# Channel-major order in PSUM for the decay and drive of a selective scan (strided matmul operand and output)

### What is the reference?

```python
# layer 0: along rows and along columns, each in both directions, sequences of 48 tokens
def step(h, inp):                       # state h: [b, 192 channels, 16]
    xt, dt, Bt, Ct = inp
    A_bar = jnp.exp(dt[:, :, None] * A)                                # "decay"
    h = A_bar * h + dt[:, :, None] * Bt[:, None, :] * xt[:, :, None]   # "drive" is the second term
    y = jnp.einsum('bdn,bn->bd', h, Ct)
    return (h, y)
# layer 1: forward only, over all 2304 tokens of an image, A is [192, 16]
deltaA = jnp.exp(delta[..., None] * A)
deltaBu = (delta * u)[..., None] * Bp[:, :, None, :]
h = a_t * h + b_t
y = jnp.einsum('bds,bs->bd', h, c_t)
```

### Which lines change?

Within each PSUM bank the 384 results lie channel by channel with 4 steps side by side, where they lay step by step with 96 channels side by side. The spread matmul reads its moving operand with the channel outside and the step inside (neighbouring elements are 192 bf16 apart); each drive matmul writes its 96 results four f32 elements apart. The readers walk the bank in its new order and so write the SBUF tiles in runs of 4 neighbouring elements, where each element lay 49 from the last. Nothing else differs.

```diff
@@ fill
             if n % 2 == 0:
                 for half in range(2):
                     ts = slice(t0 + half * GROUP // 2, t0 + (half + 1) * GROUP // 2)
-                    mm = pe.matmul(bank[:, half, 0:HD * GROUP // 2].rearrange("p (t c) -> p t c", c=HD), spread[:], rows[par][:, ts, ch], start=True, stop=True)
+                    mm = pe.matmul(bank[:, half, 0:HD * GROUP // 2].rearrange("p (c t) -> p c t", c=HD), spread[:],
+                                   rows[par][:, ts, ch].rearrange("p t c -> p c t"), start=True, stop=True)
             else:
                 for t in range(GROUP):
                     half, col = divmod(t, GROUP // 2)
-                    mm = pe.matmul(bank[:, half, col * HD:(col + 1) * HD], b_diag[par][:, t0 + t, :],
+                    mm = pe.matmul(bank[:, half, col:HD * GROUP // 2:GROUP // 2], b_diag[par][:, t0 + t, :],
                                    rows[par][:, t0 + t, ch], start=True, stop=True)
@@ ScalarE
         def pieces(bank):
-            return bank[:, :, 0:HD * GROUP // 2].rearrange("p g (t c) -> p g t c", c=HD)
+            return bank[:, :, 0:HD * GROUP // 2].rearrange("p g (c t) -> p g c t", c=HD)

         def place_of(tile, n):
             t0 = 1 + (n // 2) * GROUP
-            return tile[:, :, t0:t0 + GROUP].rearrange("p c (g t) -> p g t c", g=2)
+            return tile[:, :, t0:t0 + GROUP].rearrange("p c (g t) -> p g c t", g=2)
@@ scale_dt
-            src = p_fill[n % RING][:, :, 0:HD * GROUP // 2].rearrange("p g (t c) -> p g t c", c=HD)
-            dst = decay[h][:, :, t0:t0 + GROUP].rearrange("p c (g t) -> p g t c", g=2)
-            by = neg_a[:, h * HD:(h + 1) * HD].unsqueeze(1).unsqueeze(1).broadcast_to([128, 2, GROUP // 2, HD])
+            src = p_fill[n % RING][:, :, 0:HD * GROUP // 2].rearrange("p g (c t) -> p g c t", c=HD)
+            dst = decay[h][:, :, t0:t0 + GROUP].rearrange("p c (g t) -> p g c t", g=2)
+            by = neg_a[:, h * HD:(h + 1) * HD].unsqueeze(1).unsqueeze(3).broadcast_to([128, 2, HD, GROUP // 2])
             dve.tensor_tensor(dst, src, by, ALU.mult).then_inc(decay_out, 1)
```

### What did one profiled run look like?

How to read it: one execution, slowest core, us unless ns; L and a number is a source line. 1 busy time by engine, 2 the same in 40 slices (tenths; PEclk the granted TensorE clock), 3 DMA queues, 4 the chain that set the end, 5 groups by cost and what they waited for, 6 DMA issues and landing times. The chain is left out here.

```text
span 8728.0 us, 167778 instructions
## 1 busy us (share of the span) xinstructions
PE 6014.1 (69%) x64808; PEld 3578.5 (41%) x64808; DVE 7638.8 (88%) x4089; ACT 6504.1 (75%) x6051; POOL 4603.2 (53%) x2228
## 2 busy tenths in 40 slices
PE   5665677777777577777777798766645655555587
PEld 3332445445455344545545455433322222222243
DVE  9997899999999799999999522599969999999855
ACT  5665888888888688888888311255559999999765
POOL 8888778777777477777877100288840000000001
PEclk6555788888888798898988899855557777777788
DMA  2333444344343334444444345222234444444343
GB/s 66 89 89 88 48 51 54 50 52 53 50 52 47 44 50 53 51 52 54 50 52 54 111 145 147 87 86 84 85 70 46 46 46 48 46 47 46 46 121 95
DMA packets 1178643, 577.57 MB, mean 66 GB/s; under 512 B 949260, under 2 KB 1108120, under 8 KB 1175704
## 3 DMA queue, kind: packets, MB, share of 16 engines
q1 hardware_dynamic: 1178008, 568.29, 38.8%
HBM read 355.76 MB, written 212.34 MB: 65 GB/s over the span
## 5 line engine op out<-in xcount | busy, mean ns | idle before, releaser
L770 DVE TENSOR_TENSOR_SCAN row_state<-row_decay,row_drive 128x4704 f32<-128x4704 f32 x192 | 1914.5, 10041 | 83.7 <-ACT row_drive L685 59.6
L770 DVE TENSOR_TENSOR_SCAN col_state<-col_decay,col_drive 128x4704 f32<-128x4704 f32 x192 | 1914.2, 10041 | 80.1 <-ACT col_drive L685 54.5
L554 POOL TENSOR_TENSOR c_diag<-col_c_raw,col_mask 128x96 f32<-128x96 f32 x192 | 1488.7, 7782 | 520.5 <-PE col_p_y L595 414.2
L554 POOL TENSOR_TENSOR c_diag<-row_c_raw,row_mask 128x96 f32<-128x96 f32 x192 | 1523.5, 7964 | 449.2 <-PE row_p_y L595 380.0
L383 DVE SCALAR_TENSOR_TENSOR p_acc<-p_xpad,p_conv_w,p_acc 96x384 f32<-96x384 f32 x1536 | 1320.6, 930 | 0.0
L595 PE MATMUL col_p_y<-col_state,c_diag 128*32 128x96 f32 x18432 | 924.9, 353 | 374.8 <-DVE col_state L770 229.7
L680 ACT ACTIVATE col_decay<-col_p_fill,col_neg_a 128x768 f32<-128x768 f32 x576 | 937.8, 1628 | 270.2 <-PE col_p_fill L578 152.2
L595 PE MATMUL row_p_y<-row_state,c_diag 128*32 128x96 f32 x18432 | 913.0, 353 | 301.8 <-DVE row_state L770 213.0
L680 ACT ACTIVATE row_decay<-row_p_fill,row_neg_a 128x768 f32<-128x768 f32 x576 | 937.8, 1628 | 218.4 <-DVE row_state L770 120.1
L554 POOL TENSOR_TENSOR c_diag<-seq_c_raw,seq_mask 128x96 f32<-128x96 f32 x192 | 104.2, 572 | 1688.4 <-PE seq_p_y L610 1621.3
L746 DVE TENSOR_TENSOR_SCAN seq_inputs<-seq_decay,seq_inputs 128x1568 f32<-128x1568 f32 x288 | 981.6, 3409 | 3.2
(11 more groups left out here) (124 smaller groups left out, 9678.1 us busy)
## 6 DMA issues: line engine op xcount, KB each, us to landing
rows<-rec_dram SPq DMA_DIRECT2D x1296, 144.0 KB
rec_dram<-p_rec SPq DMA_DIRECT2D x288, 324.0 KB, 3.2
xact_dram<-p_xact SPq DMA_DIRECT2D x96, 288.0 KB, 3.3
y_dram<-row_y_sb SPq DMA_DIRECT2D x96, 288.0 KB, 2.3
y_dram<-col_y_sb SPq DMA_DIRECT2D x96, 288.0 KB, 2.4
merge_y_in<-y_dram SPq DMA_DIRECT2D x96, 288.0 KB
merge_y_in<-y_dram SPq DMA_DIRECT2D x576, 48.0 KB
b_diag<-rec_dram SPq DMA_DIRECT2D x1152, 9.0 KB
```

The costliest lines, as they stand in the source:

```text
L554: c = pool.tensor_tensor(c_diag[k][:, j::4, j * SEQ:(j + 1) * SEQ], c_raw[k][:, j::4].unsqueeze(2).broadcast_to([128, STEPS // 4, SEQ]), m ...
L770: dve.tensor_tensor_scan(flat(state[d][:])[:, way], flat(decay[h][:])[:, way], flat(drive[h][:])[:, way], 0.0, ALU.mult, ALU.add).then_inc ...
```

### How fast was the old version?

| | before |
|---|---|
| device time, median of 3 (us) | 8712.76 |
| span of the profiled execution (us) | 8728.0 |
| VectorE busy (us, share) | 7638.8, 88% |
| ScalarE busy (us, share) | 6504.1, 75% |
| TensorE matmul busy (us, share) | 6014.1, 69% |
| GpSimd busy (us, share) | 4603.2, 53% |

### Faster or slower?

Run time went up by 4.9%.

The changed kernel takes 9134.93 us (median of four runs, 9122.3 to 9150.2) against 8710.91 us for the kernel before, measured beside it: a ratio of 1.0489 (95% interval 1.0474 to 1.0504), 424 us slower.

A forecast was written before the change was run, and what follows sets the result against it. The prediction took VectorE to bound all three scan blocks. From 8713 us it took 280 for shorter scalings, added 30 for TensorE stalls and took 50 for ScalarE, about 8415; it predicted 8425 us, range 8310 to 8640.

The forecast's parts named there:

- What bounds the kernel before: All three scan blocks: VectorE bounds them, idling only 83.7 and 80.1 us in row and column blocks, almost none in sequence.
- What the readers save: Sequence block: VectorE's scaling falls from 1524 ns to 1.0 to 1.05 us; 576 of them give about 280 us.
- 280 less 30: About 280 us saved by VectorE's shorter scalings, of which TensorE's stalls around the sums may give 30 us back.
- 50 us from a faster ScalarE in the row and column blocks: A faster ScalarE removes perhaps half of the 114 us of VectorE idle time that it ends there.
- so I expect the strided read to cost little: Spread matmul on TensorE: strided read priced from the state sums at 0.5 ns a column, close to the dense spread.
- The strided write of the drive, "up to double": Drive matmuls on TensorE: the strided PSUM write costs up to double the drive's 0.5 us, hidden.
- The way to the other side: Write four times, spread double: TensorE paces row and column blocks, VectorE waits in sequence; about 8760 us; slower: chance 0.12.

### Why was the prediction wrong?

**Main cause.** The spread matmuls, which copy dt over the partitions, now read their moving operand with neighbouring elements 384 bytes apart, and this holds TensorE four times as long: 1.28 us for 768 columns (1.67 ns a column) in place of 0.33 us (0.43 ns). With that read alone made dense again, and every other instruction as changed (a kernel that leaves out the reordering of the decays, so that it shows a time and no way to the result), it took 8457 us instead of 9135, 3% less than before. With the stride moved from the read to the PSUM write, which gives the same data in the same places, it took 8559 us.

**What bounds the kernel before:** right. VectorE set the pace of all three scan blocks: it stood idle for only 84, 80 and 48 us in front of their scans and scalings.

**What the readers save** (the engines that empty the banks and now write runs of four): right in time, in part by luck. The prediction put the excess of the scattered scaling at 580 ns and a run of four at 1.0 to 1.05 us; it measured 952 ns, next to 943 ns for a dense product. This took 303 us of VectorE's busy time in the sequence block, more than the 280 forecast, and 264 us of it reached the time where TensorE does not stand in the way; 250 were forecast (280 less 30). The Trainium skill, "Advanced Engine Details and Errata", section "Memory Cachelines", says that SBUF gives full speed as long as accesses stay on the same line of 16 bytes. The trace agrees with that rule, with 1524 ns for scattered elements and 952 ns for runs of four f32, which are 16 bytes; it is no exact test, as most runs here start off a multiple of 16 bytes and so lie on two lines.

**50 us from a faster ScalarE in the row and column blocks:** wrong by a small term. With the dense spread the row block took 1950.4 us, not less than 1942.1. Of VectorE's idle time there ScalarE's share fell from 59.6 to 37.7 us, but TensorE's rose from 24.1 to 48.0 us.

**The step that failed:** "so I expect the strided read to cost little". The forecast took the 32 matmuls that sum the states, which read them 49 f32 apart, divided their 1.59 us by their 3072 columns and used 0.5 ns as the price of a strided column. Those matmuls fill only 32 columns of the array each and run four at a time: in the start times of the trace before, four start within some 30 ns and the next four 173 ns after the first four. One strided stream of 96 columns thus takes 173 ns, 1.8 ns a column, and the quotient is the rate of four streams together. The sums of the sequence block say the same, with 343 ns for 192 columns, while f32 matmuls of the norm block, which read densely, start 322 ns apart at full clock for 384 columns, 0.84 ns a column. One strided spread matmul that fills the array measured 1.67 ns a column. So the price was in the trace before, and the forecast's 0.5 ns was over three times too low. The same section of the Trainium skill, "Memory Cachelines" in "Advanced Engine Details and Errata", gives a penalty to accesses that are each on a different line. The trace agrees with it for the read as well: with the step changed from 384 to 388 bytes, which also puts each element on another line, the pair still took 1.28 us and the kernel 9159 us.

**The strided write of the drive, "up to double":** right in size, but not hidden, as TensorE had no slack left. The eight matmuls of the drive measured 0.76 us for 0.44 us, and the spread 0.61 for 0.33 us when it was written so. The Trainium skill, "Advanced Engine Details and Errata", section "Memory Cachelines", says that non-contiguous PSUM access patterns slow matmuls down significantly. The trace agrees, with a factor of 1.7 to 1.8.

**The way to the other side** named the path that came true, TensorE pacing the row and column blocks, with other causes and too low a price. It put the strided write at four times and the strided read at double, and the sum at over 1.1 us more per pair of fills with its sums; with the dense 0.44 and 0.33 us those factors give 1.65 us. Measured were 1.7 times for the write (0.32 us) and four times for the read (0.95 us), 1.27 us together (3.56 us for about 2.3). That its sum came near is luck. It paced a half (96 channels of a tile, six such pairs) at 21.5 us; the six pairs took 21.3 us, but the halves came 22.4 to 22.6 us apart, as TensorE pauses about 5 us at each turn of its loop of four halves (24 pairs and one pause, 90.3 us, by four). With 10 turns of the loop in place of 22 the changed kernel took 9006 us in place of 9135. So the row and column blocks grew by 425 us and not by 250. And its 8760 us still count on some 200 us from the sequence block; 6 came, as VectorE stood idle for TensorE 290 us there.

**Why the parts did not add up.** With only the spread and the readers of the decay changed the kernel took 8709 us, as before; with only the drive and its readers changed it took 22 us more than before; with both, 424 us more. VectorE needs 20.1 us for a half in the row and column blocks, and TensorE had slack there. The strided read used all of it (19.4 us and 1.2 us of pauses), which cost 56 and 52 us in those blocks and was hidden in the total by 109 us gained in the sequence block. The strided write cost close to nothing while slack was there; on top of the strided read it added 160 and 158 us to the row and column blocks, most of the 184 us that 576 pairs of fills at 0.32 us make, and took 103 of the 109 us back in the sequence block.

### What carries over to other kernels?

Before an operand of a matmul is read with a stride, find matmuls of the same kind and take the time from the start of one to the start of the next that uses the same columns of the array; a quotient over matmuls that run side by side gives a rate of several streams, not the price of one. When a layout has to be turned somewhere between SBUF and PSUM, here the strided write cost half of what the strided read did. Add the new work up against the slack of the engine that gets it, with its loop pauses, as its cost goes from almost nothing to nearly all of it where the slack ends.

### What did the runs show of the hardware?

- A moving operand in bf16 with 384 or 388 bytes between neighbours streamed at 1.67 ns a column against 0.43 ns densely. In f32, 196 bytes apart, it was 1.8 ns against 0.84 ns.
- The strided read took the same time at either level of TensorE's clock: in the row block after, the 768 columns took 1.28 us at the granted clock of 1.0 (2.4 GHz) and of 0.5 (1.2 GHz); in the sequence block it was 1.30 and 1.38 us. Read and written densely they took 0.33 us at the upper level and 0.61 us at the lower, and written with a stride 0.61 and 1.17 us. So the clock is not what slowed TensorE; its mean rose from 0.784 to 0.864 with the change. A dense pair at the lower level, before the change, 0.62 us from start to start, at a granted clock of 0.5 after TensorE had stood idle for 1.76 us up to 1511.32:

```profile
1512.82 0.82 PE L578 MATMUL row_p_fill<-rows,row_spread 128*128 128x384 bf16 x2
1513.44 0.85 PE L582 MATMUL row_p_fill<-rows,b_diag 128*128 128x96 bf16 x8
```

- Results written four f32 apart in PSUM took about 0.80 ns a column (0.61 us for 768) at the upper level of the clock.
- TensorE pauses about 5 us per turn of its loop of four halves (90.3 us for 24 pairs of 3.56 us), in two parts. Before the change such pauses were there too (86 us put down to issue in front of its fills from 1000 to 2500 us), and VectorE's scans covered them.
- ScalarE and VectorE write 768 f32 in runs of four, most of them off a multiple of 16 bytes, in 0.93 to 1.03 us and 0.95 us, against 1.54 to 1.63 us and 1.52 us with each element in another place.
